# Combine weights: two quads spread by TensorE instead of four, two more picked for DRAM, and loads in another order

## The diff under test

TensorE spreads quads 0 and 1 only, ahead of duos 7 and 10 (before: quads 0 to 3, ahead of duos 6, 8, 11 and 15). The transposition of the combine weights moves from duo 5 to duo 6. The rows of quads 2 and 3 are made by one new matmul (`c_pick`) that picks and adds their high and low halves from `c16`, at 16 partitions; ScalarE copies them out of PSUM. ScalarE's queue stores both parts, in two transfers (before: one by SyncE's queue). SyncE issues 14 weight loads ahead of the combine loads (before: 17), waits for both stores, and then issues one weight load after each combine load from quad 3 on, until the last six are out (before: the last three, one after every second combine load from quad 8 on). Quads 2 to 19 now come by DMA, 18 loads in place of 16.

```diff
@@ -59,11 +59,14 @@
 
 
+PICK = 2
+
+
 V = {}
 _at = 0
 for _n, _w in (("norm_w", 1), ("in_b", 4), ("dwa_b", ML), ("sym_b", ML),
                ("ha_b", 1), ("hb_b", 1), ("dwa_k", ML * DC), ("sym_k", ML * KS), ("A", ML * DS), ("BmT", ML * DS),
-               ("c", 1), ("edge", 3), ("sel", 16)):
+               ("c", 1), ("edge", 3), ("sel", 16), ("pick", 8 * PICK)):
     V[_n] = (_at, _w)
     _at += _w
@@ -112,18 +115,18 @@
 
 
-TURN_AT = 5
-SPREAD_AT = {6: 0, 8: 1, 11: 2, 15: 3}
+TURN_AT = 6
+PICK_AT = 7
+SPREAD_AT = {7: 0, 10: 1}
 SPREAD = len(SPREAD_AT)
-ES0 = 8 * SPREAD
+ES0 = 8 * (SPREAD + PICK)
 
 
 EARLY_AFTER = {0: EARLY[4:5], 1: EARLY[5:6], 2: EARLY[6:7]}
 
 ORDER = EARLY + [i for _, _, i in LATER]
 
-BEFORE_C = 17
-BESIDE_C = 0
+BEFORE_C = 14
 
 
@@ -143,7 +146,7 @@
 def build(nc, x, halo_d, hmask, vecs, mats, wmod_d, outT_d, ones2_d, isym_d, frow_d, rsgT, idf_d, w_d, out):
 
-    cd = nc.dram_tensor("combine", (E - ES0, T), F32, kind="Internal").ap()
+    cd = nc.dram_tensor("combine", (E - 8 * SPREAD, T), F32, kind="Internal").ap()
     with ExitStack() as ctx:
         def sb(name, shape, dt=F32):
@@ -208,7 +211,8 @@
 
         cwx, idf16, c16 = sb("cwx", [P, NT, P], F16), sb("idf16", [P, P], F16), sb("c16", [P, T], F16)
-        zsel = sb("zsel", [P, 8 * P], F16)
+        zsel, pick = sb("zsel", [P, 8 * P], F16), sb("pick", [P, 8 * PICK], F16)
+        cT1 = sb("cT1", [8 * PICK, T])
         dum = sb("dum", [P, 1])
         id_big = sb("id_big", [P, P])
@@ -346,17 +350,13 @@
                 load(k)
 
-            sp.wait_ge(s["cT_set"], 2)
-            sp.dma_start(cd, cT0[:]).then_inc(s["c_out"], 16)
-            for k in range(BEFORE_C, BEFORE_C + BESIDE_C):
-                load(k)
+            sp.wait_ge(s["rest_out"], 16)
             sp.wait_ge(s["c_out"], 16)
-            rest = BEFORE_C + BESIDE_C
             for quad in range(SPREAD, QUADS):
                 load_c(quad)
-                k = quad - SPREAD - CRING
-                if k >= 0 and k % 2 == 0 and rest + k // 2 < PIECES:
-                    load(rest + k // 2)
+                k = BEFORE_C + quad - SPREAD - 1
+                if BEFORE_C <= k < PIECES:
+                    load(k)
 
             for t in range(NT):
@@ -472,6 +472,7 @@
               v("sel", 0, 16).rearrange("p (c o a) -> p c o a", c=8, o=1).broadcast_to([P, 8, INTER, 2]), ACT.Copy)\
                 .then_inc(s["zs_const"], 1)
+            a(pick[:], v("pick", 0, 8 * PICK), ACT.Copy).then_inc(s["zs_const"], 1)
             act.wait_ge(s["ld_idf"], 16)
             act.wait_ge(s["k16_set"], 1)
@@ -585,6 +586,10 @@
                 a(c16[0:96], CV[0:96, 0:T], ACT.Copy).then_inc(s["cT_set"], 1)
 
+            def c_pick():
+                act.wait_ge(s["pick_ps"], 1)
+                a(cT1[:], Y[0:8 * PICK, T:2 * T], ACT.Copy).then_inc(s["pick_set"], 1)
+
             def hi(quad):
                 act.wait_ge(s["gm"], quad + 1)
@@ -601,9 +606,17 @@
                         act.wait_ge(s["sh_ps"], 1)
                         a(ss32[:], V1[:, 0:T], ACT.Silu, scale=1.0 / ES).then_inc(s["ss_set"], 1)
+                    if step == 0 and i == 1:
                         c_halves()
-                if step == 0:
-                    c_rows()
+                    if step == 1 and i == 0:
+                        c_rows()
+                    if step == 1 and i == 1:
+                        act.wait_ge(s["cT_set"], 2)
+                        act.dma_start(cd[8 * PICK:, :], cT0[:]).then_inc(s["rest_out"], 16)
+                        c_pick()
+                    if step == 2 and i == 0:
+                        act.wait_ge(s["pick_set"], 1)
+                        act.dma_start(cd[0:8 * PICK, :], cT1[:]).then_inc(s["c_out"], 16)
                 for quad in range(QUADS):
                     if not full(quad) and step == hi_step(quad):
@@ -1083,7 +1096,7 @@
                 pe.wait_ge(s["pr_set"], 1)
                 pe.wait_ge(s["cx_const"], 2)
-                pe.wait_ge(s["zs_const"], 1)
+                pe.wait_ge(s["zs_const"], 2)
                 pe.wait_ge(s["cx_set"], 2)
                 for t in range(NT):
@@ -1092,6 +1105,11 @@
                     last = turn(Y[:, t * P:(t + 1) * P], cw[:, t, ES0:], idf[:])
                 last.then_inc(s["cT_ps"], 1)
+
+            def c_pick():
+
+                pe.wait_ge(s["cT_set"], 2)
+                mm(Y[0:8 * PICK, T:2 * T], pick[0:96, :], c16[0:96, :]).then_inc(s["pick_ps"], 1)
 
             def c_spread(quad):
@@ -1111,6 +1129,8 @@
                         if duo == TURN_AT:
                             c_turn()
+                        if duo == PICK_AT:
+                            c_pick()
                         if duo in SPREAD_AT:
                             c_spread(SPREAD_AT[duo])
@@ -1138,8 +1158,12 @@
 
     places = np.arange(E)
-    for q, a_, b in np.ndindex(SPREAD, 2, 4):
+    pick = np.zeros((P, 8 * PICK), np.float32)
+    for q, a_, b in np.ndindex(SPREAD + PICK, 2, 4):
         places[8 * q + 4 * a_ + b] = 16 * (b // 2) + 4 * q + 2 * (b % 2) + a_
+        if q >= SPREAD:
+            row = 64 * (b // 2) + 4 * q + 2 * (b % 2) + a_
+            pick[[row, row + 16], 8 * (q - SPREAD) + 4 * a_ + b] = 1
 
     def paired(t):
@@ -1194,7 +1218,7 @@
         vecs = np.concatenate([blocks(u) for u in (
             w["norm_w"], w["in_b"], w["dwa_b"], w["sym_b"], w["ha_b"], w["hb_b"],
-            w["dwa_k"], w["sym_k"], w["A"], w["Bm"].T, a["L0_c"][b])] + [edge, sel], 1)
+            w["dwa_k"], w["sym_k"], w["A"], w["Bm"].T, a["L0_c"][b])] + [edge, sel, pick], 1)
         own = {"x": x.reshape(P, -1), "halo": halo, "hmask": np.diag(inside.astype(np.float32)), "vecs": vecs,
                "isym": isym}
```

More of the change, by code:

```diff
@@ L246, in build @@
             "o_ps x2_set stats2 aggr2 ve2_set cen_set t3_set rstd2_set t2_set h2T_ps x32_set xh_set xl_set "
-            "rr_hi rr_lo rsg_hi rsg_lo sdw_set lg_ps pr_set mx_set sm_set sme_set rs_set pn_set rp_set cw_set cT_ps cT_set cx_const zs_const cx_set cb_ps c_out "
+            "rr_hi rr_lo rsg_hi rsg_lo sdw_set lg_ps pr_set mx_set sm_set sme_set rs_set pn_set rp_set cw_set cT_ps cT_set cx_const zs_const cx_set cb_ps pick_ps pick_set c_out rest_out "
             "sh_ps ss_set w_hi w_lo up_ps s_done gm hi_set lo_set dn_ps y_set yT_ps fin out_st"
```

## The computation

```python
logits = x @ router_w.T + expert_bias            # 160 experts, 128 channels
probs = sigmoid(logits)
top_w, top_idx = top_k(probs, 8)
top_w = top_w / (sum(top_w) + 1e-9) * 2.5
combine = zeros(T, 160); combine[t, top_idx] = top_w
h1 = silu(einsum('th,eih->eti', x, w_gate))      # INTER = 64 per expert
h1w = h1 * combine.T[:, :, None]
routed = einsum('eti,ehi->th', h1w, w_down)
shared = silu(x @ w_gate_shared.T) @ w_down_shared.T
```

## The kernel as it stood

| what | value |
|---|---|
| median of 3 runs | 98.67 us (96.94 to 103.22) |
| the profiled execution's own time | 97.3 us |
| its span on the slowest core (core 1) | 95.2 us |
| spans of the eight cores | 91.8 to 95.2 us |
| TensorE busy | 90.4 us, 95% of the span |
| VectorE busy | 76.1 us, 80% |
| ScalarE busy | 66.0 us, 69% |
| read from HBM | 21.25 MB, 226 GB/s over the span |

### One profiled run, no edit

The page is one execution under the profiler, slowest core; times in us unless marked ns, Lnnn a source line. Parts: engine busy times, 40 slices in busy tenths (PEclk is TensorE's granted clock), DMA queues, the critical chain, the costliest instruction groups (busy, mean ns, idle before and its releaser), DMA issues.

```text
span 95.2 us, 1854 instructions; the slowest of 8 cores (91.8 to 95.2 us)
## 1 busy us (share of the span) xinstructions
PE 90.4 (95%) x668; PEld 74.3 (78%) x668; DVE 76.1 (80%) x141; ACT 66.0 (69%) x122; POOL 15.6 (16%) x47
## 2 busy tenths in 40 slices
PE   5999999999998989799999999999999999999980
PEld 3585887788996867577888888898888888888860
DVE  4437815999796899997999799898989969999531
ACT  1777406797989979989986996969698688040410
POOL 6193922499130000000000000000000000000000
PEclk9999999999999999999999999999999999999999
DMA  2689999999999999729956999998987384700001
GB/s 36 159 226 263 338 314 324 315 341 291 356 310 329 289 351 307 273 33 394 286 170 164 257 260 336 236 315 253 270 262 245 114 217 177 220 0 0 0 0 55
DMA packets 7401, 21.62 MB, mean 227 GB/s; under 512 B 1049, under 2 KB 2146, under 8 KB 7394
## 3 DMA queue, kind: packets, MB, share of 16 engines
q1 hardware_dynamic: 7232, 21.38, 75.2%
q10 hardware_dynamic: 162, 0.14, 0.5%
HBM read 21.25 MB, written 0.26 MB: 226 GB/s over the span
## 4 chain that ended last, share of the span: by engine, by line
PE 71%; DVE 7%; POOL 7%; issue 6%; ACT 6%; POOLq 1%; DVEq 0%; ACTq 0%
PE bank L1064 18%; PE bank L853 12%; PE bank L855 12%; PE bank L854 12%; PE spread L860 6%; PE bank L895 2%; ACT wg L465 2%; POOL t L448 1%; DVE s_all L802 1%; PE bank L887 1%; DVE wg L623 1%; PE spread L1106 1%; PE bank L878 1%; PE bank L893 1%; POOLq L147 1%
## 5 line engine op out<-in xcount | busy, mean ns | idle before, releaser
L578 ACT ACTIVATE s_all<-bank 128x512 f32<-128x512 f32 x40 | 22.9, 606 | 6.4 <-PE bank L855 5.6
L853 PE MATMUL bank<-x_h,wg 128*128 128x256 f16 x80 | 21.9, 273 | 0.0
L854 PE MATMUL bank<-x_h,wg 128*128 128x256 f16 x80 | 21.8, 273 | 0.0
L855 PE MATMUL bank<-x_l,wg 128*128 128x256 f16 x80 | 21.8, 273 | 0.0
L806 DVE TENSOR_TENSOR s_all<-s_all,c_all 128x1024 f32<-128x1024 f32 x16 | 19.4, 1217 | 0.0
L1064 PE MATMUL bank<-s_all,wd 128*128 128x256 f32 x80 | 18.9, 379 | 0.0
L814 DVE SCALAR_TENSOR_TENSOR g_l<-s_all,g_h 128x1024 f16<-128x1024 f32 x10 | 12.2, 1223 | 4.7 <-ACT g_h L594 4.7
L1064 PEld LDWEIGHTS bank<-s_all,wd 128*128 128x128 f32 x80 | 14.5, 190 | 1.7
L594 ACT ACTIVATE g_h<-s_all 128x1024 f16<-128x1024 f32 x10 | 10.5, 1052 | 6.4 <-DVE s_all L806 6.4
L623 DVE SCALAR_TENSOR_TENSOR wg<-wg 128x1024 f16<-128x1024 f32 x9 | 11.0, 1217 | 0.0
L855 PE MATMUL bank<-g_l,wd_h 128*128 128x256 f16 (+1 forms) x40 | 10.5, 267 | 0.0
(11 more groups left out here) (267 smaller groups left out, 136.6 us busy)
## 6 DMA issues: line engine op xcount, KB each, us to landing
c_all<-combine SPq DMA_DIRECT2D x16, 512.0 KB, 5.6
wg<-w_dram SPq DMA_DIRECT2D x10, 512.0 KB, 6.9
wd<-w_dram SPq DMA_DIRECT2D x10, 512.0 KB, 6.8
s_all<-mats_dram SPq DMA_DIRECT2D x1, 513.0 KB, 6.1
s_all<-mats_dram SPq DMA_DIRECT2D x2, 256.0 KB, 6.4
rsd<-rsgT_dram SPq DMA_DIRECT2D x1, 288.0 KB, 8.0
s_all<-wmod_dram SPq DMA_DIRECT2D x1, 256.0 KB, 6.4
c_all<-outT_dram SPq DMA_DIRECT2D x1, 192.0 KB, 6.5
```

The lines of the kernel that those rows point to most:

```text
L578: a(s_slot(quad, duo % 2 * 2 * T, 2 * T), U[duo % URING][:], ACT.Silu, scale=1.0 / ES).then_inc(s["s_done"], 1)
L853: mm(dst, lh, rh, start=start, stop=False)
L854: mm(dst, ll, rh, start=False, stop=False)
L855: return mm(dst, lh, rl, start=False, stop=stop)
```

## Forecast, written ahead of the run

It took TensorE to set the end with VectorE just behind. TensorE's 0.7 us would be lost waiting for VectorE, about 1 us later, a sum of about +0.5 to +1 us: 99.2 us, range 96.9 to 101.4.

## Timing with the edit

Slower: a run takes 5.5% more time than it did.

The changed kernel takes 102.16 us (median of 4 runs, 101.62 to 103.45) beside 97.81 us of the kernel before: 1.055 times as long, 95% interval 1.044 to 1.066. It is slower by over 2%, and the time lies above the range that was forecast. In this document medians are over all runs, while the factors with intervals leave out runs in a slower state of the chip.

A forecast was written before the change was run, and what follows sets the result against it.

The forecast's parts named there:

- what bounds the kernel: At the kernel's end: TensorE sets it, but only just, with VectorE side by side, so a gain needs both.
- VectorE's delay: In the middle of the mixture: VectorE falls 2.3 to 3 us behind and stands about 1 us later at the end.
- The time of one transfer: In the load queue up to quad 8: each 512 KB transfer takes 1.52 us, at 345 GB/s.
- The first landing: First combine load behind the store: estimated to land at 44 us, so quad 2 also waits until then.
- The start: Issue of the combine loads after the store: expected at about 41 us, as before.
- what VectorE takes back: VectorE's idle times, 0.96 us before 77.00 and some 0.4 us per pair of quads, take back about 1.5 us.
- TensorE's saving: On TensorE: two spreads of about 0.4 us fall away, one pick of about 0.15 us comes, 0.7 us less.

## Looking back

### Why the prediction was wrong

**Main cause.** VectorE multiplies the quads in order, and in the changed kernel it stands waiting for combine rows. Quads 2 and 3 no longer have theirs in PSUM, so it wants quad 2's rows from DRAM before they can have come, and the loads of quads 4 to 8 are held up by weight loads between them. VectorE also splits the weights that TensorE needs, and on the eight cores TensorE stood 3.2 to 6.0 us for its splits. The mixture stage, from the probabilities to the last addition, grew from 61.06 us to 65.2 us in the mean of the cores, and the kernel from 97.81 to 102.16 us. With the combine loads made free of the stores, and so starting some 7 us earlier, and all else kept, the kernel took 98.38 us beside 98.19 us of before, with a stage of 61.0 us. With the waits for the stores kept and the same other source of the loads, it took 102.77 us.

The two parts need each other. The new order of loads with four quads still spread by TensorE took 0.991 of before: VectorE has two more quads to do before it wants a load. The two-quad spread with the old order of loads took 1.022, mostly through the wait for quad 2, 5.0 to 7.9 us on six cores. Together they take 1.055. How much each weight load hurts depends on its place: with 17 ahead, three loads after quads 3 to 5 gave 1.065, after quads 6, 8 and 10 they gave 1.022.

**Right: what bounds the kernel.** I said that TensorE sets the end with VectorE right behind it, so that a gain needs both. The stage of 61.06 us on all eight cores bears out the first. After the change the chain of the slowest core runs over VectorE's last split (94.34 us) to TensorE's last group (95.71 us), and TensorE's shorter program gains nothing there.

**The step that failed: VectorE's delay.** I summed 2.3 to 3 us at quad 8, of which about 1 us would be left at the end. Core 5 has 6.0 us at quad 8, counted from the probabilities, and 3.5 us at the last split; the mean stage is 4.1 us longer. The term that was too small is the time of one 512 KB transfer:
- The time of one transfer. I took 1.52 us, from 345 GB/s, for each of 11 transfers. From quad 2 to quad 8 core 5 needs 66.12 - 46.16 = 19.96 us for 11 transfers, 1.81 us each. This makes 3.2 us. The 345 GB/s were three microseconds of one core, with weight loads alone. Over ten microseconds (24 to 34 us) weight loads ran at 304 to 330 GB/s on the eight cores of before, and with combine loads in the queue (54 to 66 us) it was 282 to 314 GB/s with the engines' DMA share at 1.00 to 1.04. So the traces of before already held a slower rate.
- The first landing. I took 3 us from the issue at about 41 us. It was 5.2 us on core 5 (40.85 to 46.06), with the loads behind it in the same queue. This makes 2.2 us.
- The start. Here I was wrong the other way. I held it at 41 us, 9.2 us after the probabilities of core 1 of before (31.81 us). After the change it follows the core's own probabilities, 7.35 us behind them on core 5 and 8.0 us in the mean. This takes back 1.8 us on core 5. In the kernel before the loads start at 40.7 to 41.7 us on every core, whenever the probabilities came, 11.8 us behind them in the mean: on six cores the store is issued behind weight loads, and on all of them it takes 4.3 to 5.9 us to land.

From the 2.3 us the three terms lead to 2.3 + 3.2 + 2.2 - 1.8 = 5.9 us, which is core 5's delay. The last two nearly cancel: quad 2 was to be had 12.2 us after the probabilities and was had at 12.7, while VectorE was ready for it at 10.5. The rest is the rate of the queue.

I also left out that the ring of four ties each load to VectorE: from quad 6 on a load is issued only when VectorE has finished the quad four before it, so that a late VectorE delays its own loads.

The Trainium skill, HBM Reference, section Specifications (TRN2), puts the effective rate at about 358 GB/s for a core when both cores of a pair stream. The trace stays below that: 292 to 311 GB/s on the eight cores between 44 and 64 us of the changed kernel, at a DMA share of 0.84 to 1.00.

**Too small: what VectorE takes back.** I said about 1.5 us; core 5 took back 2.6 us (6.0 late at quad 8, 3.5 at the last split). This error went the kernel's way.

**Too small: TensorE's saving.** I said 0.7 us for two spreads less and one pick more. The run without waits for stores has a stage 1.47 us shorter than before on three cores. Of the difference of 0.8 us, about 0.5 could be idle times of TensorE around the old places, 0.32 us ahead of the transposition and 0.50 us ahead of quad 1's spread, less 0.34 us ahead of the pick; the rest is open, and none of this was run by itself. The saving exists, and in the changed kernel it is lost in TensorE's waits for VectorE.

### What to carry to other kernels

Work taken off the busiest engine and put on a trip through DRAM must be checked against the first moment at which an in-order consumer wants it, not against the total: here the rows were wanted 10.5 us after the probabilities and were had at 12.7. Once such loads are urgent, other loads between them in the queue delay the consumer, so put bulk loads behind the point where it has gained a lead. Ask also what else the waiting engine makes for others: here the splits of weights. Take the time of a transfer from a long stretch that carries the same mixture of transfers, and look at every core; a short stretch of one core gave 345 GB/s where 282 to 314 were to be had.

### What the runs showed of the hardware

The rate of a full queue was not one number. On the eight cores of before, weight loads alone ran at 304 to 330 GB/s (24 to 34 us, mean 315, DMA share 0.99 to 1.01), and a mixture of weight and combine loads at 282 to 314 GB/s (54 to 66 us, mean 302, DMA share 1.00 to 1.04). Whether the combine loads' repeated reading of the same rows makes the small difference was not tried.

A store from ScalarE's queue still shared the engines with SyncE's loads. The 16 KB store took 1.4 to 3.1 us from issue to landing on the eight cores with 14 weight loads ahead, and 3.5 to 5.8 us with 17 ahead. The combine loads, which wait for it, then started 11.0 us after the probabilities in place of 8.0. The Trainium skill, DMA: Bandwidth & Descriptors, section Issuing engines are not separate DMA queues, says that transfers started by different engines end on the same 16 DMA engines and interleave. The trace agrees: the store itself landed later. On core 5 it was issued at 39.69 us with 17 ahead, took 3.5 us, and the first combine load went out at 43.30 us.

TensorE's granted clock fell to half in the first third on some cores: 5 in the tenths of PEclk is 1.2 of 2.4 GHz. In the changed kernel the probabilities came at 33.5 us on core 5 and at 27.8 us on core 6, with the same program. Of these 5.7 us, 2.4 came from a load of matrices that landed later (TensorE's matmuls behind it start at 8.51 and 6.08 us), and 3.2 from the stretch behind it, in which core 5 had the lower clock (8.2 us against 4.9 us up to the same matmul). The kernel before has such a core too, core 2, with a granted clock of 0.50 from 10 to 12 us.

The record of the clock did not show every slow stretch. On core 1 of before it reads 1.00 throughout, but eight matmuls on the warm-up tile take 1.89 us from 9.44 us on, 1.80 us on core 2 with its lower clock and 1.05 us on core 3. Mean times of equal matmuls are the second witness.

A wait in the mixture could bring the clock down as well. It fell after TensorE had stood for 2.0 us (core 2 of the changed kernel) and for 4.0 us (core 3 of the two-quad spread with the old order of loads), but not after 2.5 us on core 0 of the changed kernel.
